# Constant experts for the one-block jobs of a mixture-of-experts kernel, and an earlier job table

### Which function is being tuned?

```python
# x: 2 x 1024 tokens of 256; context: 2 x 77 tokens; 16 heads of 16
x = x + tanh(g_xattn) * cross_attention(layernorm(x), ctx, mask, q_w, k_w, v_w, ...)
# 8 experts, each 256 -> 1024 -> 256, every token goes to its two best
def ffn(x, gate_w, w1, w2):
    probs = softmax(x @ gate_w)
    top_p, top_i = top_k(probs, 2)
    comb = scatter(top_i, top_p / sum(top_p))
    h = gelu(einsum("bnd,edf->benf", x, w1))
    return einsum("bne,bend->bnd", comb, einsum("benf,efd->bend", h, w2))
x = x + tanh(g_ffn) * ffn(layernorm(x), gate_w, w1, w2)
```

### What does the change do?

- The one-block jobs become eight. Job `NP + e` belongs to expert `e`, so its expert is a constant of the program; an expert with an even number of blocks has a job of stand-in rows. The table covers the two-block jobs alone and has fewer steps.
- The full table is computed ahead of the data of the first two jobs instead of behind the first split.
- The sync engine loads job 2's rows amid the stand-in rows instead of ahead of them.
- In the pipeline, VectorE makes the low half of the queries ahead of the split of the weights; in step `NT + 1` the slots too, and in step `NT + 3` the early table comes later.
- GpSimd makes and sends the stand-in rows a step sooner, and scatters the third group's rows in one go.
- The down uses the register that its up has loaded, and ScalarE runs one idle gelu ahead of the jobs.

```diff
-    NU = 2 * NP + E - 1
-    NJ = NP + E - 1
+    NU = 2 * NP + E
+    NJ = NP + E
...
             for k in range(GT):
                 sp.wait_ge(rows_sent[k], 32 * (NT // GT - 1))
-            for i in range(EP):
-                load_rows(i)
+            load_rows(0)
+            load_rows(1)
             sp.wait_ge(blk_ready, 1)
             sp.wait_ge(dump_sent, 32)
             for e in range(E):
+                if e == E // 2:
+                    for i in range(2, EP):
+                        load_rows(i)
                 sp.reg_load(r, padi[0:1, e:e + 1])
...
             def stand_in_rows():
-                pool.wait_ge(w_lo, by_pool(NT - 1))
-                pool.wait_ge(w_lo_v, by_vector(NT - 1))
+                pool.wait_ge(q_ps, NT)
...
+            def scatter_while_last_tile(s, u, grp):
+                pool.wait_ge(xn2_ready, NT - 2)
+                pool.wait_ge(slots_ready, grp + 1)
+                pool.wait_ge(row_meta, grp * 2 + 2)
...
+                scatter(0, grp)
+                scatter(1, grp)
+                pool.wait_ge(xn2_ready, NT - 1)
+                scatter(2, grp, (0,))
+                deviation(s, u)
+                scatter(2, grp, (1,))
+                pool.wait_ge(xn2_ready, NT)
+                scatter(3, grp)
+
             def step(s, u, grp):
+                if s == NT + 1:
+                    stand_in_rows()
+                    stand_in_sent()
                 if s == NT + 2:
-                    stand_in_rows()
+                    scatter_while_last_tile(s, u, grp)
+                    return
...
+            act.activation(idle[:, :], gains[:, 0:1], ACT.Gelu_apprx_tanh)
...
             def expert_of(i):
-                if i == EP:
+                k = jobs[i]
+                if k >= NP:
+                    return k - NP
+                if k == EP:
                     pe.wait_ge(blk_ready, 3)
-                pe.reg_load(ereg, blk_e[0:1, i:i + 1])
-                return pe.snap(ereg, min_val=0, max_val=E - 1)
+                pe.reg_load(ereg[k % 2], blk_e[0:1, k:k + 1])
+                return pe.snap(ereg[k % 2], min_val=0, max_val=E - 1)
 
             def up(i):
...
-                e = expert_of(i)
+                e = expert[i] = expert_of(i)
...
             def down(i):
...
-                e = expert_of(i)
+                e = expert[i]
...
-                if s == NT + 3:
-                    early_table()
...
                     dve.bn_aggr(mv2[:, a, :], stat2[:, a, :]).then_inc(mv2_done, 1)
+                if isinstance(s, int) and s == 0:
+                    block_diagonal_keys()
+                t, a = s, u % 2
+                if live(t):
+                    dve.wait_ge(q_hi, NG * (t + 1))
+                    for g in range(NG):
+                        dve.scalar_tensor_tensor(out=qT[:, a, 1, g, :], in0=pQ[:, g * P:(g + 1) * P],
+                                                 scalar=qb16[:, g:g + 1], in1=qT[:, a, 0, g, :],
+                                                 op0=ALU.add, op1=ALU.subtract).then_inc(q_lo, 1)
                 t = s - 5
                 if live(t):
                     dve.wait_ge(logit_ps, t + 1)
                     dve.tensor_copy(logit[:, t, :], pO[:, LO:LO + E]).then_inc(logit_sb, 1)
+                if s == NT + 3:
+                    early_table()
+                if s == NT + 1:
+                    share_out(grp, grp * GT)
+                    give_slots(grp, grp * GT)
                 j = s - WS
                 if live(j):
                     dve.wait_ge(w_hi, j * 2 + 2)
                     for c in (1, 0)[pool_makes(j):]:
                         dve.scalar_tensor_tensor(out=W[:, j * 2 + c, 1, :], in0=Wf[:, j * 2 + c + AHEAD, :], scalar=WSCALE,
                                                  in1=W[:, j * 2 + c, 0, :], op0=ALU.mult, op1=ALU.subtract).then_inc(w_lo_v, 1)
-                if isinstance(s, int) and s == 0:
-                    block_diagonal_keys()
-                t, a = s, u % 2
-                if live(t):
-                    dve.wait_ge(q_hi, NG * (t + 1))
...
-                if grp is not None and u == 1:
+                if grp is not None and u == 1 and s != NT + 1:
                     share_out(grp, grp * GT)
                     give_slots(grp, grp * GT)
...
             def xb_copy(i):
...
-                dve.tensor_tensor(weighed[:, n:n + c, :], rec[:, :, WTS], owner[:, n:n + c, :], ALU.mult).then_inc(meta_done, 1)
-                dve.wait_ge(meta_done, 3 * i + 2)
-                dve.tensor_reduce(blk_w[:, n:n + c], weighed[:, n:n + c, :], AX.X, ALU.add).then_inc(meta_done, 1)
+                if c == 1:
+                    e = D + 1 + jobs[i] - NP
+                    dve.tensor_copy(blk_w[:, n:n + 1], rec[:, 0, e:e + 1]).then_inc(meta_done, 2)
+                else:
...
+            full_table()
             xb_copy(0)
             xb_copy(1)
             for i in range(NJ):
                 if i > 0 and i + 1 < NJ:
                     xb_copy(i + 1)
                 split(i)
-                if i == 0:
-                    full_table()
```

More of the change, by code:

```diff
@@ L51, in flamingo_moe_block @@
     NP = B * L * 2 // (2 * MB)
-    NU = 2 * NP + E - 1
-    NJ = NP + E - 1
+    NU = 2 * NP + E
+    NJ = NP + E
     EP = 3
     EU = 2 * EP
-    units = [[2 * i, 2 * i + 1] if i < NP else [NP + i] for i in range(NJ)]
-    first_unit = [u[0] for u in units] + [NU]
+    jobs = list(range(NJ))
+    units = [[2 * n, 2 * n + 1] if n < NP else [NP + n] for n in jobs]
+    first_unit = [sum(len(u) for u in units[:i]) for i in range(NJ + 1)]
     first_step = [KF * MB // 512 * u for u in first_unit]
@@ L129, in flamingo_moe_block @@
         over = xn[:, :, :].rearrange("p a d -> p (a d)")[:, NU * E:NU * E + E * NT].rearrange("p (e k) -> p e k", e=E)
[L130 to L138, removed]
+        cum = setup_view(E * E, "spare").rearrange("p (s e k) -> p s e k", s=1, e=E)
+        NB = 2 * NP
+        pastP = setup_view(NB * (E + 1), "spare").rearrange("p (j e) -> p j e", j=NB)
+        owner = setup_view(NB * E, "spare").rearrange("p (j e) -> p j e", j=NB)
+        rowP = setup_view(NB * E, "spare")[0:1, :].rearrange("p (j e) -> p j e", j=NB)
+        named = setup_view(NB * E, "spare")[0:1, :].rearrange("p (j e) -> p j e", j=NB)
+        lent["wqs"] = [wqs[:, :, :, :].rearrange("p s k n -> p (s k n)").bitcast(F32), 0]
+        zrows = setup_view(RW, "wqs")
         weighed = xn[:, :, :].rearrange("p a d -> p (a d)")[:, 0:NU * E].rearrange("p (j e) -> p j e", j=NU)
-        upto = setup_view(E * E, "spare").rearrange("p (e k) -> p e k", e=E)
+        upto = setup_view(E * E, "wqs").rearrange("p (e k) -> p e k", e=E)
         uexp, urow, srow = (probT[0:1, 4 * D + o:4 * D + o + n]
@@ L172, in flamingo_moe_block @@
         held = sb("held", [P, 1], F32)
+        idle = sb("idle", [P, 1], F32)
         mx = sb("mx", [P, 2, H], F32)
@@ L200, in flamingo_moe_block @@
         held_by = sb("held_by", [P, 2, E], F32)
-        end = sb("end", [P, 2, E], F32)
+        end = sb("end", [P, E], F32)
         estep = sb("estep", [1, E], F32)
@@ L206, in flamingo_moe_block @@
         coef = sb("coef", [1, 2, E], F32)
-        blk_e = sb("blk_e", [1, NJ], I32)
+        blk_e = sb("blk_e", [1, NP], I32)
         blk_r = sb("blk_r", [1, NU], I32)
@@ L524, in stand_in_sent, with scatter @@
                 pool.dma_start(out[B * L:B * L + P, :], zrows[:, 0:D]).then_inc(dump_sent, 16)
-            def scatter(k, g):
-                for c in range(2):
+            def scatter(k, g, ways=(0, 1)):
+                for c in ways:
                     pool.indirect_dma_start(
@@ L543, in deviation @@
                     pool.tensor_tensor(rstd2[:, a, :], ve2[:, a, :], neghalf[:, 0:1], ALU.pow).then_inc(rstd2_done, 1)
+            def scatter_while_last_tile(s, u, grp):
+                pool.wait_ge(xn2_ready, NT - 2)
+                pool.wait_ge(slots_ready, grp + 1)
+                pool.wait_ge(row_meta, grp * 2 + 2)
+                pool.wait_ge(held_made, grp)
+                pool.tensor_tensor(held[:, :], neghalf[:, 0:1], neghalf[:, 0:1], ALU.mult).then_inc(held_made, 1)
+                scatter(0, grp)
[6 more added lines that the diff above has]
+                scatter(3, grp)
             def step(s, u, grp):
+                if s == NT + 1:
+                    stand_in_rows()
+                    stand_in_sent()
                 if s == NT + 2:
-                    stand_in_rows()
+                    scatter_while_last_tile(s, u, grp)
+                    return
                 if grp is not None and u == 2:
@@ L556, in step @@
                     scatter(0, grp)
-                    if s == NT + 2:
-                        deviation(s, u)
                     scatter(1, grp)
-                    if s == NT + 2:
-                        stand_in_sent()
-                if grp is not None and u == 3:
+                if grp is not None and u == 3 and s != NT + 3:
```

(67 more changed lines are left out.)

4 lines of the change are left out of this document (removed).

### Where does the old version spend its time?

How to read it: one execution, slowest core, us unless ns; L and a number is a source line. 1 busy time by engine, 2 the same in 40 slices (tenths; PEclk the granted TensorE clock), 3 DMA queues, 4 the chain that set the end, 5 groups by cost and what they waited for, 6 DMA issues and landing times.

```text
span 445.1 us, 10382 instructions
## 1 busy us (share of the span) xinstructions
PE 365.2 (82%) x3458; PEld 319.2 (72%) x3458; DVE 263.7 (59%) x682; ACT 195.2 (44%) x362; POOL 181.5 (41%) x258
## 2 busy tenths in 40 slices
PE   0736878889898986329699999999999999999990
PEld 0625767768787786318589989999889989877770
DVE  0368988799889898636815555555555554443420
ACT  1246999786966972005123333333333333322210
POOL 7315483477755873762102222222222222332121
PEclk9956899676866785558979999999999999999996
DMA  6999990001100200242432223222322222241212
GB/s 202 296 382 303 325 328 19 20 13 63 62 13 25 98 26 12 100 146 63 127 70 49 49 49 49 49 49 49 51 50 49 37 37 37 37 63 25 25 13 24
DMA packets 31144, 38.85 MB, mean 87 GB/s; under 512 B 3435, under 2 KB 27960, under 8 KB 31096
## 3 DMA queue, kind: packets, MB, share of 16 engines
q1 hardware_dynamic: 22856, 28.38, 20.5%
q0 software_dynamic: 7248, 9.72, 12.1%
q10 hardware_dynamic: 992, 0.09, 0.2%
HBM read 25.28 MB, written 12.90 MB: 86 GB/s over the span
## 4 chain that ended last, share of the span: by engine, by line
PE 62%; DVE 17%; issue 7%; DMA 5%; SPq 2%; ACT 2%; POOL 2%; POOLq 0%; DVEq 0%; ACTq 0%
PE pS L940 24%; PE pP L959 21%; PE pO L796 7%; DMA prob<-in_v_b 2%; DVE mx L1169 2%; DVE qT L1237 2%; DVE prob L1176 2%; DVE X L1211 1%; PE pP L787 1%; DVE stat L1216 1%; DVE att L1205 1%; PE pO L851 1%; PE pO L915 1%; DMA rows<-token_rows 1%; POOL token_rows L529 1%
## 5 line engine op out<-in xcount | busy, mean ns | idle before, releaser
L592 POOL DMA_INDIRECT out<-rows,blk_tok x39 | 61.0, 1564 | 174.7 <-ACT rows L725 145.7
L940 PE MATMUL pS<-probT,W 128*128 128x256 f16 (+1 forms) x1104 | 118.2, 263 | 0.0
L940 PEld LDWEIGHTS pS<-probT,W 128*128 x1104 | 99.9, 100 | 15.4 <-issue 0.3
L959 PE MATMUL pP<-W 128*128 x936 | 105.9, 273 | 3.4 <-issue 3.0
L959 PEld LDWEIGHTS pP<-W 128*128 128x128 f16 x936 | 90.8, 98 | 15.1 <-issue 4.5
L1374 DVE CAST W<-prob 128x512 f16<-128x512 f32 x78 | 33.6, 431 | 94.0 <-PE pP L959 76.6
L714 ACT ACTIVATE prob<-pS 128x512 f32<-128x512 f32 x78 | 46.7, 598 | 62.4 <-PE pS L940 62.4
L725 ACT ACTIVATE rows<-pP,blk_w 128x256 f32<-128x256 f32 x39 | 16.8, 472 | 93.3 <-PE pP L959 93.3
L1376 DVE TENSOR_TENSOR W<-prob,W 128x512 f16<-128x512 f32 x78 | 54.0, 692 | 2.7
L577 POOL TENSOR_TENSOR W<-W 128x256 f16<-128x256 f32 x72 | 46.0, 671 | 7.0 <-ACT W L702 7.0
L796 PE MATMUL pO<-vbd,probT 128*128 128x51 f32 (+1 forms) x320 | 47.3, 304 | 0.0
(11 more groups left out here) (189 smaller groups left out, 399.3 us busy)
## 6 DMA issues: line engine op xcount, KB each, us to landing
W<-in_w SPq DMA_DIRECT2D x16, 1024.0 KB, 6.0
rows<-token_rows SPq DMA_DIRECT2D x39, 132.5 KB, 2.6
X<-in_x SPq DMA_DIRECT2D x4, 512.0 KB, 9.7
out<-X SPq DMA_DIRECT2D x16, 128.0 KB, 1.8
token_rows<-W SPq DMA_DIRECT2D x8, 132.5 KB, 1.9
out<-rows,blk_tok POOLq DMA_INDIRECT x39, 4.0
token_rows<-rows,sloti POOLq DMA_INDIRECT x32, 2.9
prob<-in_wkT SPq DMA_DIRECT2D x1, 256.0 KB
```

The source lines that it names most:

```text
L592: pool.indirect_dma_start(out=out[:, :], out_offset=bass.IndirectOffsetOnAxis(ap=blk_tok[:, n:n + 1], axis=0), in_=yb[:, i % 2, h, :], in_ ...
L940: mm = pe.matmul(hbank[s % NS][:, m * w:(m + 1) * w], We[:, at(e), k, ws, f * P:(f + 1) * P].rearrange("p o n -> p (o n)"), xT[:, xp, k, : ...
L959: mm = pe.matmul(ybank[i % 2][:, h * D:(h + 1) * D], hidS[:, s % NS, hp, m * w + h * P:m * w + (h + 1) * P], We[:, at(e), 2 + f // (KF // ...
```

### How fast was the old version?

| what | value |
|---|---|
| time, median of 3 runs | 445.78 us (445.29 to 448.71) |
| the profiled execution's own time | 447.32 us |
| its span | 445.1 us |
| TensorE busy (matmul) | 365.2 us, 82% |
| VectorE busy | 263.7 us, 59% |
| ScalarE busy | 195.2 us, 44% |
| GpSimd busy | 181.5 us, 41% |
| the chain that ended last: TensorE, VectorE, issue, DMA | 62%, 17%, 7%, 5% |
| granted clock, 170 to 200 us | 0.50 |
| granted clock, 232 to 430 us | 1.00 |
| register operations on TensorE's queue within the ups, 390 to 430 us | 160, of 46 ns |

### What did the forecast say?

From 200 us on TensorE was taken to bound the kernel. Terms of -3, -6.5, -3.5 and -4 us summed to -17, about -15.5 with a discount for the table, giving 430.5 us, range 424.5 to 437.

### What happened to the run time?

The kernel now needs 3.8% less time.

The changed kernel takes 429.97 us (median of 4 runs, 426.63 to 431.8); the kernel before takes 447.25 us beside it (median of 4, 445.29 to 453.49). The ratio is 0.9619, with a 95% interval of 0.9529 to 0.971: 3.8% faster. The profiled execution took 426.63 us, the fastest of the four, so its span (424.8 us) shows a little more gain than the median does.

A forecast was written before the change was run, and what follows sets the result against it.

The forecast's parts named there:

- 1.5 off for the table: On the whole sum: a discount for the table takes the gain from 17 us to about 15.5.
- One-block jobs: Stretch from 378.21 to 434.03 us: constant experts give eight jobs at 6.04 us each, about 53 instead of 55.8: -3 us.
- The stall before the third up: Join of the first jobs: the 3.8 us wait and the up at 7.80 instead of 5.40 us both go: -6.5 us.
- The start of the jobs: First up, before at 200.41 us: third group's scatters end 5 us sooner, the table now stands ahead, so -3.5 us.
- The attention: TensorE's 9.0 us of waits for the queries' low half: the weight split leaves that place, VectorE nearly full: -4 us.
- The way to a slower end: Single jobs keep 7.6 us, table ahead of first split starts it later, attention gives nothing: near 452 us; slower: 0.02.

### Why was the prediction right?

The forecast was 430.5 us, 424.5 to 437, and the kernel took 429.97 us. The direction and the two main mechanisms were right. The size of one of them was off by half, that of a third term too, and the fourth was not shown. The closeness of the total is luck. The forecast added up 3 us for the one-block jobs, 6.5 for a stall between the first jobs, 3.5 for their earlier start and 4 for the attention, 17 in all, and took 1.5 off for the table, which the 3.5 already allowed for. The medians lie 17.3 us apart. In the traces the first three terms gave 15.9 us instead of 13, so the medians leave 1.4 for the attention instead of 4; the profiled pair, 20.3 us apart, has 4.7 there.

**The main cause.** The gain is two repairs of about the same size, and most of it lies outside the attention. Of the 20.3 us between the two profiled executions, 6.7 lie in the one-block jobs, whose experts became constants, and 7.5 between the first up and the first one-block up, where the earlier table removed a stall; only 1.7 lie between the last tile and the first up, and 4.7 in the attention, where runs with the same code differ by more than that.

**One-block jobs: right mechanism, size off by half.** The forecast said that registers which address the expert slow the one-block ups, and counted 3 us of gain in spite of an eighth job. It was 6.7 us in the traces (55.8 to 49.1 us). With the eight constant jobs and their smaller table in the kernel before, and the rest of the change left out, the kernel took 441.75 us against 447.95, a gain of 6.1 us by the ratio (0.9864, interval 0.9816 to 0.9912). The mis-sized step was to take the first one-block up, 3.05 us, for an up that is free of registers: the trace has 32 register operations of 46 ns for this one as for the later ones, only that 11 of them ran ahead of it, from 376.8 us, while TensorE still had wide matmuls to do. Free of them it takes 2.68 us, and a job 5.52 instead of the predicted 6.04.

With the experts read from a register again, and all else as changed, the stage took 59.8 us: the constants are worth 10.7 us in eight jobs. In that run an up took 4.3 us and held 32 register operations of 46 ns, 1.47 us of the 1.6 us by which it exceeds 2.68. The whole kernel took 437.98 us (ratio 0.9715 against 0.9619), some 4 us more and not 10.7; the size therefore rests on the stage, which repeats within 0.1 us, and not on the whole time. In full: an eighth job of the old kind would bring the stage to 63.4 us (55.8 + 7.6); with registers it was 59.8, and the 3.6 between go with the second load of the register ahead of each down, which that run also lacks (0.47 us of "issue" or so in seven jobs); the constants take off 10.7 more. Matmuls twice as wide do not show this cost: the 24 of a one-block down took 2.62 us to the start of the next step in the kernel before, with 15 register operations beside them (390.74 to 393.36 us), and 2.62 us in the changed kernel without any (375.13 to 377.75).

The Trainium skill, page "TensorE: Matmul & The Clock Gate", section "Wait — 56ns, not 53.3ns?", gives 55.8 ns from start to start for a matmul of 128 columns at full clock. The trace agrees: 2.68 us for 48 of them is 55.8 ns.

**The stall before the third up: right.** The forecast had 6.5 us for a wait for the fourth job's rows and for the slow up behind it. The stage gained 7.5 us, which also holds a shorter first up (6.74 against 7.37 us). The cause is the place of the table. With it behind the first split again the kernel took 436.44 us (ratio 0.969); the counts came at 207.4 us, the stand-in rows behind them, the load of the fourth job's rows at 217.3 us, and TensorE waited 5.1 us and then ran its up in 6.88 us. That the clock falls in the wait is seen in the kernel before: TensorE idled from 218.7 to 222.5 us, and the granted clock was 1.00 from 219 to 221 and 0.50 (1.2 GHz) from 223.4 to 227, in the first half of the third up.

**The start of the jobs: half the size.** The forecast had 3.5 us for scatters that end sooner, less the table. In the profiled pair it was 1.7. The table in front takes more of it than counted: it makes the first up wait 1.88 us for VectorE, though its rows are there. With the table in front, the stage from the last tile to the first up took 48.13 us with the sooner scatters and slots, and 47.61 with these alone put back (427.67 us for the kernel, ratio 0.9465). So their sooner place gives nothing that can be seen in this kernel; the table behind it is what the first up waits for. With the table behind the split, the stage took 45.31 us with the sooner scatters and slots and 50.09 in the run that had only the constant jobs. These 4.8 us are not the measured worth of the scatters and slots, since the early table, the stand-in rows and the idle gelu differ too, and three traces with the old places lie between 48.43 and 50.09 us.

**The attention: open.** The forecast had 4 us for making the low half of the queries ahead of the split of the weights. TensorE's wait for them fell from 9.0 to 2.0 us in 100, as foreseen, and its wait for the normalised input grew from 2.0 to 5.3. The time decides nothing: with the order put back in the changed kernel the ratio was 0.9606 against 0.9619, no loss; with the order alone in the kernel before the mean of six runs was 4.5 us lower, but they lay from 438.37 to 447.22 us. Over all eight traces the attention took 148.1 us on average with the new order (five traces, 143.86 to 152.68) and 150.1 with the old one (three, 149.15 to 150.67). A term of 4 us cannot be read from one pair of traces where the same code varies by 9.

**The way to a slower end** was that one-block jobs keep 7.6 us with constants. They did not; and with registers kept, a job took 7.1 us and the kernel was still faster than before (ratio 0.9715, interval 0.9659 to 0.9771).

### What carries over to other kernels?

Where short matmuls read their weights at an address held in a register, count the register operations on TensorE's queue beside them: an up of 48 short matmuls paid 1.6 us for 32 of them, while matmuls twice as wide kept their pace. One more job with an address fixed in the program can be cheaper than a shorter list with a table. When work is moved forward, ask what the next step will wait for then: with the table in front, rows that came sooner only waited for VectorE. And judge a change of a few us by the stage that it touches, where that stage repeats: the constants moved their stage by 10.7 us, in traces that agree within 0.1, and the whole time by some 4.

### What did the runs show of the hardware?

- The cost of the register operations does not show in the first ups of a series. In the run with registers the two ups near two-block downs took 2.93 and 3.01 us, and all later ones 4.2 to 4.3; in the kernel before 3.05, 3.08 and then 4.15 to 4.31. The first of a series is no measure of the rest. Of the 32 register operations of the first up in the kernel before, which starts at 378.21 us, 11 ran ahead of it from 376.8 us, during the down of a two-block job; those of the up at 401.12 us began at 401.0.
- The attention stage, where TensorE is busy 84 to 87 us of 100, has no steady time: 143.86, 145.86, 147.53, 150.75 and 152.68 us in five traces with the same order of queries. The granted clock between 20 and 44 us was 0.72 in the shortest of them and 0.50 in the longest, but it was 0.72 too in two traces with the old order, which took 149.15 and 150.67 us.
- The whole time mostly goes with the mean granted clock of the execution. Eleven executions of the kernel before lay between a span of 441.5 us at 0.877 and 447.9 at 0.850, and four with the scatters put back between 420.4 at 0.911 and 430.5 at 0.859; the four with the table behind the split do not follow this (431.1 us at 0.863, 433.9 at 0.875). Whether the clock is the cause or longer waits lower it was not tried.
- ScalarE's table load for the first gelu took 1.28 us. It moved from 201.27 us, amid the first up, to 185.65 us, where ScalarE had been idle; its own share of the gain was not measured.
